# Windowed attention in fp32: mask and row maximum in one VectorE instruction

**Profile.** How to read it: one execution, slowest core, us unless ns; L and a number is a source line. 1 busy time by engine, 2 the same in 40 slices (tenths; PEclk the granted TensorE clock), 3 DMA queues, 4 the chain that set the end, 5 groups by cost and what they waited for, 6 DMA issues and landing times.

```text
span 347.4 us, 7118 instructions
## 1 busy us (share of the span) xinstructions
PE 329.5 (95%) x2320; PEld 284.3 (82%) x2320; DVE 261.0 (75%) x749; ACT 198.8 (57%) x406; POOL 209.2 (60%) x353
## 2 busy tenths in 40 slices
PE   8899998999998999999999999999999999999981
PEld 6597856999898998898989989986889886877750
DVE  5989898675789798788787877766953766477873
ACT  3367225567768759668569677666754336313521
POOL 5600156879687776974976884746575335235782
PEclk9999999999999999999999999999999999999997
DMA  7999975232323232232241200008900000000797
GB/s 271 261 321 353 343 216 182 93 114 69 109 74 114 71 98 88 62 119 65 62 122 62 86 9 2 0 0 271 314 1 2 1 2 0 0 0 3 291 393 283
DMA packets 40934, 42.79 MB, mean 123 GB/s; under 512 B 3245, under 2 KB 32045, under 8 KB 40898
## 3 DMA queue, kind: packets, MB, share of 16 engines
q1 hardware_dynamic: 38944, 40.19, 35.4%
q10 hardware_dynamic: 1666, 1.49, 1.3%
q0 software_dynamic: 288, 0.66, 0.7%
HBM read 32.18 MB, written 8.39 MB: 117 GB/s over the span
## 4 chain that ended last, share of the span: by engine, by line
PE 56%; DVE 14%; POOL 7%; issue 7%; ACT 7%; DMA 6%; SPq 1%; DVEq 0%; ACTq 0%; POOLq 0%
PE psum L456 13%; PE psum L457 12%; PE psum L458 12%; PE psum L1741 4%; PE psum L2003 3%; DMA xT<-in_xT 3%; POOL X L604 3%; PE psum L1770 3%; DMA encw<-in_enc,rowi 2%; ACT th L1320 2%; DVE st L971 2%; PE psum L1721 2%; PE psum L1805 1%; DVE xhT_lo L958 1%; PE psum L1952 1%
## 5 line engine op out<-in xcount | busy, mean ns | idle before, releaser
L456 PE MATMUL psum<-GW_hi,hT_hi 128*128 128x292 f32 (+1 forms) x256 | 78.6, 307 | 0.0
L458 PE MATMUL psum<-GW_lo,hT_hi 128*128 128x292 f32 (+1 forms) x256 | 74.0, 289 | 0.0
L457 PE MATMUL psum<-GW_hi,hT_lo 128*128 128x292 f32 (+1 forms) x256 | 73.9, 289 | 0.0
L604 POOL TENSOR_TENSOR X<-X,th 128x512 f32<-128x512 f32 x32 | 38.3, 1196 | 29.0 <-ACT th L1320 28.5
L456 PEld LDWEIGHTS psum<-GW_hi,hT_hi 128*128 128x128 f32 x256 | 48.5, 189 | 1.8 <-issue 1.4
L457 PEld LDWEIGHTS psum<-GW_hi,hT_lo 128*128 128x128 f32 x256 | 48.4, 189 | 0.0
L458 PEld LDWEIGHTS psum<-GW_lo,hT_hi 128*128 128x128 f32 x256 | 48.1, 188 | 0.0
L599 POOL TENSOR_TENSOR hT_lo<-xT,hT_hi 128x512 fp32r<-128x512 f32 x30 | 39.1, 1304 | 2.0 <-DVE stack L982 2.0
L971 DVE BATCH_NORM_STATS2 st<-X 128x6 f32<-128x512 f32 x32 | 22.2, 693 | 22.6 <-POOL X L604 22.6
L456 PE MATMUL psum<-xhT_hi,w_hi 128*128 128x256 f32 x128 | 38.0, 297 | 1.1 <-issue 1.0
L457 PE MATMUL psum<-xhT_hi,w_lo 128*128 128x256 f32 x128 | 36.1, 282 | 0.0
(11 more groups left out here) (316 smaller groups left out, 919.0 us busy)
## 6 DMA issues: line engine op xcount, KB each, us to landing
xT<-in_xT SPq DMA_DIRECT2D x32, 256.0 KB, 2.8
X<-in_x SPq DMA_DIRECT2D x32, 256.0 KB, 3.5
out<-ost SPq DMA_DIRECT2D x32, 256.0 KB, 2.8
WhhT<-in_WhhT SPq DMA_DIRECT2D x1, 3072.0 KB, 12.9
WihT<-in_WihT SPq DMA_DIRECT2D x4, 768.0 KB, 6.8
Wo<-in_wo ACTq DMA_DIRECT2D x4, 256.0 KB, 4.4
WvpT<-in_WvpT SPq DMA_DIRECT2D x4, 256.0 KB, 5.2
WaT<-in_WaT SPq DMA_DIRECT2D x1, 1024.0 KB, 12.1
```

The source lines that it names most:

```text
L456: pe.matmul(out, w_hi, m_hi, start=start, stop=False)
L457: pe.matmul(out, w_lo, m_hi, start=False, stop=False)
L458: return pe.matmul(out, w_hi, m_lo, start=False, stop=stop)
L604: pool.tensor_tensor(tile_x(r), tile_x(r), halves(th[:, :]), ALU.add).then_inc(S("x2"), 1)
```

**Timings so far.**

| | before |
|---|---|
| profiled execution, device time | 349.35 us |
| span of the core | 347.4 us |
| TensorE matmul busy | 329.5 us (95%) |
| VectorE busy | 261.0 us (75%) |
| GpSimd busy | 209.2 us (60%) |
| ScalarE busy | 198.8 us (57%) |

**Computes.**

```python
mask = (idx[None, :] < attn_start[:, None]) | (idx[None, :] > attn_end[:, None])
score = jnp.einsum('nqh,hk,nlk->nql', decoder_h_t, W_a, encoder_outputs)
score = jnp.where(mask[:, None, :], -1000000000.0, score)
align = jax.nn.softmax(score, axis=2)
...
context = jnp.einsum('nql,nlh->nqh', align * gauss[:, None, :], encoder_outputs)
cat = jnp.concatenate([context, decoder_h_t], axis=2)
return jnp.tanh(cat @ W_c.T)
...
x = x + _L0_xcond_ref(ctx_1024, _layernorm(x, axis=-1), _lenS2, condB_pt, L0_xcond_W_a, L0_xcond_W_c)
x = x + _L0_ffn_ref(_layernorm(x, axis=-1), ...)
```

**Modification.** The addition of the mask and the reduction become one instruction, whose reduction gives the maximum with its own sign; the product behind it multiplies by -1 as well. The semaphore on which VectorE waits for its own score instructions is raised once per tile by them instead of twice.

```diff
-    negmax, nmr, e, ev, esum, erec = (small("negmax", 1), small("nmr", 1), ...
+    rowmax, nmr, e, ev, esum, erec = (small("rowmax", 1), small("nmr", 1), ...
...
         def scores_max(s):
             v.wait_ge(S("sc"), s + 1)
             b = s // TPB
-            link(v.tensor_tensor(scm[:, :], OA[s % 2][:, SC:SC + WS], madd[:, b * WS:(b + 1) * WS], ALU.add), "soft")
-            link(v.tensor_reduce(negmax[:, :], scm[:, :], AX.X, ALU.max, negate=True), "soft")
+            link(v.tensor_tensor_reduce(scm[:, :], OA[s % 2][:, SC:SC + WS], madd[:, b * WS:(b + 1) * WS], 1.0, -3.0e38,
+                                        ALU.add, ALU.max, rowmax[:, :]), "soft")
             v.wait_ge(S("sd1"), s // 2 + 1)
-            v.tensor_scalar(nmr[:, :], negmax[:, :], rr1[:, s % 4:s % 4 + 1], None, ALU.mult).then_inc(S("nmr"), 1)
+            v.tensor_scalar(nmr[:, :], rowmax[:, :], rr1[:, s % 4:s % 4 + 1], -1.0, ALU.mult, ALU.mult).then_inc(S("nmr"), 1)
```

More of the change, by code:

```diff
@@ L290, in program @@
     r2all = small("r2all", NT)
-    negmax, nmr, e, ev, esum, erec = (small("negmax", 1), small("nmr", 1), small("e", WS), small("ev", 1),
+    rowmax, nmr, e, ev, esum, erec = (small("rowmax", 1), small("nmr", 1), small("e", WS), small("ev", 1),
                                       small("esum", 1), small("erec", 1))
```

**Effect.** The edit hardly moved the run time (-0.34%).

With the change the kernel takes 347.92 us in the median of 22 runs (346.52 to 349.3), beside 349.12 us for the kernel before in 22 runs of the same chip (347.54 to 350.38). The ratio is 0.9966 with a 95% interval of 0.9953 to 0.9978: 1.2 us less, and 0.8 to 1.6 us by the interval.

What follows compares the result with a forecast made beforehand. The prediction took TensorE and the chain of waits through the score work as close limits, with only TensorE's idle time to win: 349.7 - 0.5 = 349.2 us, 8 times in 10 between 348.2 and 350.9 us.

Steps and rivals of the forecast that it cites:

- within 0.3%: Whole kernel: a time within 0.3% of before, chance 0.53; faster by over 0.3% had 0.25, slower by over 0.3% 0.22.
- The score work is on the path in the earlier tiles, and TensorE limits what a shorter one can give: Main loop, 62 to 110 us: waits run through the score work, yet TensorE is busy 47.32 of 48 us.
- The fused instruction takes 0.25 to 0.30 us, so 0.15 us per tile is won: VectorE's score work: about 0.15 us per tile, some 2 us over about 14 tiles between 62 and 146 us.
- TensorE idles 0.68 and 0.66 us in two stretches; take 0.5 us in all and nothing from the other tiles: TensorE's idle time from 62 to 110 and 134 to 146 us caps the gain at half a microsecond.
- The product with a second multiplication keeps its time: VectorE's product pass behind the fused instruction: the second multiplication should add no time.
- The way to slower: Separate readout of the maximum: step to the product 0.52 us against 0.42 to 0.45, 0.1 us each in 14 tiles, 351.1 us.

**Why the prediction was right about the chain and wrong about its cap.**

The kernel became 1.2 us faster (ratio 0.9966, interval 0.9953 to 0.9978), where 0.5 us and most likely "within 0.3%" had been forecast; 0.5 us less would have been a ratio of 0.9986, outside the interval. 347.92 us lies below the range that was given, 348.2 to 350.9. Part of that miss is bad luck with the starting point: the kernel before itself ran 0.6 us lower beside it (349.12 us) than in the three runs that the forecast started from, and 0.9966 of their 349.7 us would be 348.5, inside the range.

The main cause of the gain is the time between a tile's scores and the bias of its exponential, which fell from 0.45 to 0.23 us. With a reduction of the same length put back ahead of the product that makes the bias, fused instruction and all, the ratio was 0.9996 (0.9982 to 1.0011). With the same reduction put behind that product, so that only VectorE's occupancy came back, it stayed at 0.9973 (0.9957 to 0.9988). ScalarE works in a fixed order and has the normalised rows and the tanh behind the exponential, and TensorE waits for those at a few tiles. ScalarE waited for the bias in 30 tiles before, in 20 with the change, in 28 with the reduction put back ahead and in 19 with it behind.

"The loop" below is the time from the first to the last of the 32 tiles, taken in one trace of each kernel at the start of ScalarE's copy of a tile's turned weights: 190.71 us before, 188.95 with the change, 190.39 with the reduction put back ahead of the product, 188.71 with it behind. Point by point:

- *The score work is on the path in the earlier tiles, and TensorE limits what a shorter one can give.* The first half held: one more reduction per tile cost 1.58 us by tile 11 and 0.9% of the kernel in all. The second half was incomplete. The loop won 1.76 of the 7 us that 32 tiles could give (32 by 0.22), and in the tiles 3 to 8, where it won least, the chain of waits now runs through GpSimd's residual, its split of the next tile and its second scale; ScalarE waits for that scale 9 times instead of twice. The forecast named TensorE alone as the next limit. That it is GpSimd is read from the chain and the waits; no run made its work shorter.
- *The fused instruction takes 0.25 to 0.30 us, so 0.15 us per tile is won.* Mis-sized: 0.22 us. The instruction took 186 ns, no longer than the addition alone at 185, and the readout started 0.11 us after it. The row that the estimate was taken from, 285 ns on average, held one instruction of 1.19 us; the other 31 took 0.25 to 0.26 us.
- *TensorE idles 0.68 and 0.66 us in two stretches; take 0.5 us in all and nothing from the other tiles.* This is the step that failed. It took TensorE's idle time by busy rows as the cap. It left out the stretches from 40 to 62 and from 110 to 134 us, where TensorE idled 1.94 and 1.02 us, and it called the stretch from 146 us on full because it was busy for 83.95 of 84 us. The loop won 0.25 us by tile 2, 0.38 at tile 12 and 0.46 behind tile 17, all in places priced at nothing. Of the two stretches that were priced, the 0.66 us fell to 0.31, and the two pauses that make up the 0.68 us stayed as they were (0.86 and 0.38 us from start to start before, 0.87 and 0.38 after). At 195.65 us of the kernel before, TensorE's next start came 0.33 us later instead of 0.12, with busy time covering all but 0.05 us of the pause.
- *The product with a second multiplication keeps its time.* It did: 214 ns before and after.
- *The way to slower: the maximum comes out by a separate readout, and the step to the product takes 0.52 us.* The condition was met, as the profile shows 32 readouts; its price was not: 82 ns overlapped with the instruction, and the whole step took 0.23 us.

What stays open: with the time put back ahead of the product, the loop was still 0.32 us shorter than before. It won 0.37 us at tile 12 and 0.18 at tile 25, and gave 0.15 back at tile 13. At tile 12 two VectorE products took 2.46 us together in the trace of the kernel before, 1.55 with the time put back and 0.58 with the change. So about 1.4 us of the loop's 1.76 goes with the score chain in these traces, and what it won at the tiles 12 and 25 is not shown to be the chain's. Single steps also move for other reasons: with the reduction behind the product tile 2 came 0.42 us earlier than with the change alone, at the same time between scores and product. The loop's 1.76 us is one trace against one, and the measured 1.2 a difference of medians; the start and the end of the kernel, outside the loop, took 155.8 to 157.0 us in the six traces.

**What to carry to other kernels.**

Price a step in a dependent chain by the time from its start to its successor's start (0.45 against 0.23 us here), not by its busy time, and expect to keep only what the next limit leaves: here a quarter of it in the loop. Don't take an engine's busy share for saturation when its instructions overlap; look at the spacing of their starts, and at which tile each pause lies. When a time is suspected, put it back once ahead of the consumer and once behind it: the two runs tell a late operand from an occupied engine. And look behind a mean: one instruction of 1.19 us among 32 raised the row that the fused one was priced from by a tenth.

**What was not expected of the hardware.**

The fused addition and maximum over 36 columns took 186 ns, as long as the addition alone (185 ns), though it does one operation more; the other instruction of that width with two tensors and two operations took 0.25 to 0.26 us in 31 of the 32 tiles.

Small VectorE products took several times as long in some places, with GpSimd's tensor work beside them. In the kernel before, at the step that later won 0.38 us (start us, duration us):

```profile
107.69 1.19 POOL L604 TENSOR_TENSOR X<-X,th 128x512 f32<-128x512 f32 x1
107.90 0.99 DVE L1007 TENSOR_TENSOR kr<-krec,r2all 128x4 f32<-128x4 f32 x1
108.83 1.29 POOL L599 TENSOR_TENSOR hT_lo<-xT,hT_hi 128x512 fp32r<-128x512 f32 x1
108.92 1.47 DVE L1011 TENSOR_TENSOR A<-kept,kr 128x256 f32<-128x256 f32 x1
```

After the change both run just ahead of GpSimd's residual, which starts at 106.56 us:

```profile
105.92 0.16 DVE L1007 TENSOR_TENSOR kr<-krec,r2all 128x4 f32<-128x4 f32 x1
106.12 0.42 DVE L1011 TENSOR_TENSOR A<-kept,kr 128x256 f32<-128x256 f32 x1
```

0.99 became 0.16 us and 1.47 became 0.42 us with no change to either. VectorE's busy time fell by 11.7 us. About half of that is the edit's own: the score instructions ahead of the product were busy for 12.0 us before and 6.2 after, as the readouts overlap with the fused instructions. Most of the rest is one product of the mask at the kernel's start, which took 5.68 us before and 0.46 after. It is not the cause of the gain: it took 5.66 us with the reduction put back ahead of the product and 5.67 with it behind, where the gain stayed. That GpSimd's work beside them stretches these products is argued from the timelines, no run isolated it, and it is not the whole of it: GpSimd's next tensor instruction started 0.37 us after the mask product in both kernels.
